# Inverse softmax sums as eight rows, spread over the partitions by DMAs, in the heads of a graph attention

**Trace summary.** How to read it: one execution, slowest core, us unless ns; L and a number is a source line. 1 busy time by engine, 2 the same in 40 slices (tenths; PEclk the granted TensorE clock), 3 DMA queues, 4 the chain that set the end, 5 groups by cost and what they waited for, 6 DMA issues and landing times. The chain is left out here.

```text
span 441.4 us, 8061 instructions; the slowest of 8 cores (438.3 to 441.4 us)
## 1 busy us (share of the span) xinstructions
PE 388.3 (88%) x3156; PEld 196.1 (44%) x3156; DVE 373.0 (85%) x559; ACT 282.3 (64%) x447; POOL 110.3 (25%) x87
## 2 busy tenths in 40 slices
PE   3999899868898999999999999997987888898773
PEld 1334655623444545445454554563773422243222
DVE  1617985499999999999999999739966999999984
ACT  2102121448877888878888878716665697999943
POOL 0624300300000101001010101000000478999960
PEclk9999999998999999999999999999799999999997
DMA  7987800140000000000000000000005000000001
GB/s 186 320 187 167 278 7 1 25 166 1 1 3 1 1 0 4 1 1 1 1 1 2 0 2 1 1 1 1 2 1 190 1 1 1 1 0 0 1 0 24
DMA packets 12340, 17.55 MB, mean 40 GB/s; under 512 B 7056, under 2 KB 8592, under 8 KB 12176
## 3 DMA queue, kind: packets, MB, share of 16 engines
q1 hardware_dynamic: 12304, 17.05, 13.4%
HBM read 16.78 MB, written 0.26 MB: 39 GB/s over the span
## 5 line engine op out<-in xcount | busy, mean ns | idle before, releaser
L769 ACT ACTIVATE l_probs<-l_probs,l_neg_max 128x1024 f32<-128x1024 f32 x64 | 73.9, 1154 | 14.7 <-DVE l_neg_max L867 14.7
L779 ACT ACTIVATE l_probs_t<-pair 128x512 f32<-128x512 f32 x124 | 67.0, 594 | 21.7 <-PE pair L582 21.6
L855 DVE TENSOR_TENSOR l_scaled_scores<-wide,adj_rows 128x1024 f32<-128x1024 f32 x64 | 77.9, 1217 | 3.4 <-PE wide L568 2.9
L867 DVE CUSTOM_DVE_ANT_0 l_probs<-l_scaled_scores,l_probs 128x1024 f32<-128x1024 f32 x64 | 77.6, 1213 | 0.0
L568 PE MATMUL wide<-l_keys,l_xt 64*128 64x512 f32 x256 | 70.1, 623 | 0.3 <-DVE l_scaled_scores L855 0.3
L596 PE MATMUL spare<-l_probs_t,xn 128*64 128x256 f32 x480 | 58.6, 386 | 0.0
L582 PEld LDWEIGHTS pair<-ident,l_probs 64*128 64x128 f32 x1008 | 37.1, 140 | 45.7 <-issue 38.6
L582 PE MATMUL pair<-ident,l_probs 64*128 64x64 f32 x1008 | 45.3, 230 | 10.8 <-ACT l_probs_t L779 6.3
L596 PEld LDWEIGHTS spare<-l_probs_t,xn 128*64 128x64 f32 x480 | 31.7, 136 | 30.2 <-issue 8.3
L862 DVE TENSOR_SCALAR l_probs<-l_scaled_scores 128x1024 f32<-128x1024 f32 x64 | 43.5, 680 | 0.0
L1645 DVE SCALAR_TENSOR_TENSOR adj_rows<-wide,l_agg_f,l_beta 128x1024 f32<-128x1024 f32 x32 | 40.8, 1276 | 1.3 <-ACT l_c_and_cbeta L1540 0.7
(11 more groups left out here) (380 smaller groups left out, 617.3 us busy)
## 6 DMA issues: line engine op xcount, KB each, us to landing
adjT<-in_adjT SPq DMA_DIRECT2D x8, 512.0 KB, 11.6
adj_rows<-in_adj SPq DMA_DIRECT2D x8, 512.0 KB, 11.2
adjT_early<-in_adjT SPq DMA_DIRECT2D x1, 2048.0 KB, 9.7
l_adjT_late<-in_adjT SPq DMA_DIRECT2D x1, 2048.0 KB, 9.0
l_w_raw<-in_weight SPq DMA_DIRECT2D x1, 1024.0 KB, 15.8
l_w_raw<-in_weight SPq DMA_DIRECT2D x2, 256.0 KB, 9.0
l_whT<-in_WhT SPq DMA_DIRECT2D x2, 256.0 KB, 16.3
l_wh<-in_Wh SPq DMA_DIRECT2D x2, 256.0 KB, 9.2
```

The costliest lines, as they stand in the source:

```text
L769: nc.scalar.activation(a.probs[q % RING][:, :], a.probs[q % RING][:, :], ACT.Exp, bias=a.neg_max[:, col:col + 1], scale=-1.0, accum_out=a. ...
L779: nc.scalar.activation(a.probs_t[n % 2][:, :, turned_columns(c, t)], half_of(k.pair, t).rearrange("p (m n) -> p m n", n=F), ACT.Copy).then ...
L855: nc.vector.tensor_tensor(by_parity(a.scaled_scores[q % 2][:, :]), by_parity(k.wide[q % 2][:, :]), adj_by_parity(q % NC), ALU.mult).then_i ...
L867: nc.vector.tensor_tensor_reduce(out=a.probs[q % RING][:, :], in0=a.scaled_scores[q % 2][:, :], in1=a.probs[q % RING][:, :], scale=-1.0, s ...
```

**Old kernel.**

- time, median of 3 runs: 442.49 us (442.17 to 443.53)
- profiled execution, its own time: 443.13 us
- its span, slowest core: 441.4 us (cores 438.3 to 441.4)
- busy over the span: PE, DVE, ACT, POOL: 388.3, 373.0, 282.3, 110.3 us
- ScalarE copy of a half, 128x512 (L779): 594 ns
- ScalarE exponential, 128x1024 (L769): 1154 ns
- GpSimd spread of the inverse sums (L961) x7: 616 ns each
- DMA queue q1: 12304 packets, 17.05 MB, 13.4% of 16 engines' span

**Reference program.**

```python
def gat_layer(x, graph, W, b):
    h = x @ W
    s = jnp.einsum('bnd,bmd->bnm', h, h) * graph
    s = jnp.where(s == 0.0, NEG_INF, s)
    a = jax.nn.softmax(s, axis=2)
    return jnp.einsum('bnm,bmd->bnd', a, h) + b
heads = jax.vmap(lambda W, b: gat_layer(flow_x, graph, W, b))(Wh, bh)
...
x = jax.nn.leaky_relu(cat, negative_slope=0.01)
out = gat_layer(x, graph, W_out, b_out)
```

**Patch.** For the first seven heads, TensorE turns `rinv` itself by one transpose into eight rows of 128, ScalarE copies those 8 x 128 values to `rinv_rows`, and SyncE issues eight DMAs (four pairs of chunks, two halves), each reading one row of 512 bytes and writing it to 64 partitions of `inv`. The context product waits for two semaphores of those DMAs. VectorE's inversion stands one step earlier than before, the sums slot on TensorE one step earlier as well, and GpSimd's spread of these heads is gone. The last head keeps its path. The diff, cut to its core:

```diff
-        slots += [(done + 1, "sums", i)] * (i < heads - 1) + [(done + 7, "mix", i)] * (i < heads - 2)
+        slots += [(done, "sums", i)] * (i < heads - 1) + [(done + 7, "mix", i)] * (i < heads - 2)
...
+    inv_spread = [sem(f"inv_spread{t}") for t in range(2)]
...
+        @block.sync
+        def _(sp):
+            if prefetch is not None:
                 sp.dma_start(k.adjT_early[:, :, :], prefetch[0:(NC - k.late_chunks) * P, :].rearrange("(c p) n -> p c n", p=P)).then_inc(k.adjT_loaded, 16)
+            for i in range(NI - 1):
+                sp.wait_ge(slot_read, slot_of["sums", i] + 1)
+                if i >= 1:
+                    sp.wait_ge(ctx_ready, i)
+                for t in range(2):
+                    for j in range(G):
+                        sp.dma_start(a.inv[tile_of(t), j * P:(j + 1) * P], a.rinv_rows[2 * j + t:2 * j + t + 1, :].unsqueeze(1).broadcast_to([1, F, P])).then_inc(inv_spread[t], 16)
...
                 elif kind == "sums":
-                    pe.wait_ge(rinv_spread, i + 1)
-                    for j in range(G):
-                        last = nc.tensor.transpose(k.bank_m[:, j * P:(j + 1) * P], a.rinv_of[:, 2 * j:2 * j + 2, :].rearrange("p t f -> p (t f)"), k.ident[:, :])
+                    pe.wait_ge(rinv_ready, i + 1)
+                    last = nc.tensor.transpose(k.bank_m[0:NC, 0:P], a.rinv[:, :], k.ident[:, :])
...
                 elif kind == "sums":
                     if i >= 1:
-                        act.wait_ge(ctx_ready, i)
-                    nc.scalar.activation(a.inv[:, :], k.bank_m, ACT.Copy).then_inc(slot_read, 1)
+                        for t in range(2):
+                            act.wait_ge(inv_spread[t], 16 * G * i)
+                    nc.scalar.activation(a.rinv_rows[:, :], k.bank_m[0:NC, 0:P], ACT.Copy).then_inc(slot_read, 1)
...
             def context(i):
 
                 dve.wait_ge(values_done, 2 * i + 2)
-                dve.wait_ge(slot_read, slot_of["sums", i] + 1)
+                for t in range(2):
+                    dve.wait_ge(inv_spread[t], 16 * G * (i + 1))
...
-                if c == 0 and i >= 1:
-                    invert_sums(i - 1)
+                if c == NC - 1 and i < NI - 1:
+                    invert_sums(i)
...
-            def spread_inverse(i):
-
-                pool.wait_ge(rinv_ready, i + 1)
-                pool.wait_ge(filled, min(NC * i + 12, ST))
-                if i >= 1:
-                    pool.wait_ge(slot_done, slot_of["sums", i - 1] + 1)
-                nc.gpsimd.tensor_copy(a.rinv_of[:, :, :], a.rinv[:, :].unsqueeze(2).broadcast_to([P, NC, F])).then_inc(rinv_spread, 1)
...
+        a.rinv_of, a.rinv_rows = sb("rinv_of", [P, NC, F]), sb("rinv_rows", [NC, P])
```

More of the change, by code:

```diff
@@ L549, in attention_pass @@
     with nc.Block() as block:
-        if prefetch is not None:
-            @block.sync
-            def _(sp):
+        @block.sync
+        def _(sp):
+            if prefetch is not None:
                 sp.dma_start(k.adjT_early[:, :, :], prefetch[0:(NC - k.late_chunks) * P, :].rearrange("(c p) n -> p c n", p=P)).then_inc(k.adjT_loaded, 16)
+            for i in range(NI - 1):
[5 more added lines that the diff above has]
+                        sp.dma_start(a.inv[tile_of(t), j * P:(j + 1) * P], a.rinv_rows[2 * j + t:2 * j + t + 1, :].unsqueeze(1).broadcast_to([1, F, P])).then_inc(inv_spread[t], 16)
         @block.tensor
@@ L697, in part_of_sums @@
             def part_of_sums(p):
-                pe.wait_ge(rinv_spread, NI + p)
+                pe.wait_ge(rinv_spread, p + 1)
                 if p == 0:
@@ L874, in invert_sums @@
                 if i >= 1:
-                    dve.wait_ge(rinv_spread, i)
+                    dve.wait_ge(slot_done, slot_of["sums", i - 1] + 1)
                 nc.vector.reciprocal(a.rinv[:, :], a.sums[:, col:col + NC]).then_inc(rinv_ready, 1)
@@ L909, in invert_part @@
                 dve.wait_ge(probs_ready, ST - G + p * G)
-                dve.wait_ge(rinv_spread, NI - 1)
+                dve.wait_ge(slot_done, slot_of["sums", NI - 2] + 1)
                 nc.vector.reciprocal(a.rinv[:, p * G:(p + 1) * G], a.sums[:, col:col + G]).then_inc(rinv_ready, 1)
@@ L953, in _ @@
             pool.wait_ge(mask_step, 7)
-            def spread_inverse(i):
-                pool.wait_ge(rinv_ready, i + 1)
-                pool.wait_ge(filled, min(NC * i + 12, ST))
-                if i >= 1:
-                    pool.wait_ge(slot_done, slot_of["sums", i - 1] + 1)
-                nc.gpsimd.tensor_copy(a.rinv_of[:, :, :], a.rinv[:, :].unsqueeze(2).broadcast_to([P, NC, F])).then_inc(rinv_spread, 1)
-            spread_inverse(0)
             for i in range(NI - 2):
-                if i + 1 < NI - 1:
-                    spread_inverse(i + 1)
                 pool.wait_ge(slot_read, slot_of["mix", i] + 1)
@@ L978, in _ @@
                 pool.wait_ge(rinv_ready, NI + p)
-                pool.wait_ge(slot_done, slot_of["sums", NI - 2] + 1)
                 nc.gpsimd.tensor_copy(a.rinv_of[:, own, :], a.rinv[:, own].unsqueeze(2).broadcast_to([P, G, F])).then_inc(rinv_spread, 1)
@@ L1242, in graph_attention @@
         a.neg_max, a.sums, a.rinv = sb("neg_max", [P, 2 * NC]), sb("sums", [P, 2 * NC]), sb("rinv", [P, NC])
-        a.rinv_of = sb("rinv_of", [P, NC, F])
+        a.rinv_of, a.rinv_rows = sb("rinv_of", [P, NC, F]), sb("rinv_rows", [NC, P])
         a.inv, a.ctx, a.leaky = sb("inv", [P, H2]), sb("ctx", [P, H2]), sb("leaky", [P, N])
```

**Outcome.** Run time went up by 2.8%.

| kernel | time, us | ratio to the kernel before of the same chip (95% interval) |
|---|---|---|
| before | 442.56 | |
| after | 455.26 (454.45 to 456.25) | 1.0279 (1.0264 to 1.0295) |

The change costs 12.7 us. The profiled execution took 455.06 us on its own, with a span of 453.4 us on core 1; the other cores' spans are 451.1 to 453.3 us.

A forecast was written before the change was run, and what follows sets the result against it. VectorE was taken to set the pace, TensorE right behind; waiting for late DMAs, less regained score waits, plus the slot's push made 0.3 us a head, 2 us over seven heads: 444.5 us, range 440.0 to 450.0.

The forecast's parts named there:

- VectorE sets the pace, so a wait of VectorE is time: Over six heads of 24.4 us each, VectorE is busy 143.3 of 146.3 us, TensorE 139.8.
- The moment at which SyncE starts, and 0.60 us for each issue: Value products end at 196.99, SyncE starts near 197.8; eighth DMA starts 4.2 us after the first.
- The other way, 0.4 us for each issue: SBUF-to-SBUF DMAs issue faster, tile there near 203.3, nothing waits: 440.0 us; faster by over 0.3% had chance 0.25.
- The landing of the last DMA, taken as 2.2 to 2.8 us from small loads: Last part of the inverse-sums tile there at 204.2 to 204.8; context product had started at 203.76 without waiting.
- the wait of 0.5 to 1.0 us a head: VectorE stands still this long at the context product, until the last part of the tile has landed.
- a landing slower by 1 us: Case of the new DMAs landing later than assumed: it would add 7 us.
- TensorE gets ahead while VectorE waits, which gives back the 0.5 us a head of waiting for scores: During VectorE's wait at the context product TensorE gains, so the 0.5 us score wait later in the head goes.
- The push by this slot: TensorE's sums slot one step earlier pushes one set of scores back by 0.1 to 0.2 us.
- the net of +0.3 us a head: Each head longer by 0.1 to 0.7 us, taken as 0.3; seven heads make 2 us, 444.5 us.
- A shorter group of transposes is worth 2 to 3 us if nothing waits for the DMAs, 440.0 us: TensorE's transposes shrink from 0.66 to perhaps 0.25 us, 0.4 us a head; VectorE loses at most 0.5 us waiting.
- The direction: Whole kernel slower by over 0.3%, chance 0.53; within 0.3% had 0.22, faster by over 0.3% had 0.25.

**Why the prediction was wrong.**

The main cause: the 128 x 512 tile of inverse sums arrives too late. In the head read closely, the last of eight DMAs has landed 8.1 us after ScalarE's copy of the eight rows and the context product starts after 8.3 us, but VectorE is ready for it after 6.5 us. Over seven heads VectorE waits 11.3 us for these DMAs (1.0 to 2.1 us each), of the 12.7 us lost. Started 1.8 us earlier relative to VectorE, the same eight DMAs left the kernel 1.0 us slower instead (442.85 against 441.85 us), and no context product waited; issued behind the same copy but into a tile that nobody reads, they gave 442.79 us.

- *VectorE sets the pace, so a wait of VectorE is time.* Right: its idle time between the first and seventh context product grew by 10.2 us, and the stretch by 10.7 us.
- *The moment at which SyncE starts, and 0.60 us for each issue.* Right to 0.3 us. The start was forecast 0.8 us behind the value products and came 0.5 us behind; the eighth issue was forecast 4.2 us after the first and came 4.5 us after it (202.4 to 206.9). VectorE came to the product 6.5 us after the copy, where 6.1 us were forecast. The other way, 0.4 us for each issue, did not come: the median was 0.58 us.
- *The landing of the last DMA, taken as 2.2 to 2.8 us from small loads.* Wrong, and the larger miss. These DMAs land after 3.3 us in the median, the eighth of the head read closely after 3.6 us. The loads it was read from had a source row for each target row; the new DMAs read one row of one partition 64 times. With 64 source rows instead, at the same size and count, they landed after 1.9 us and the kernel took 446.64 us. With two DMAs that read 2048 bytes 64 times from one row, 128 KB each, the landings were 7.0 and 10.5 us and the kernel took 480.42 us. So the wait of 0.5 to 1.0 us a head became 1.6 us. The prediction had priced a landing slower by 1 us at 7 us more, 451.5 us; the median landing came 0.5 to 1.1 us later than it assumed. The Trainium skill, page "SBUF — State Buffer", section "Door 1: The DMA port swizzle", says that four neighbouring partitions share one DMA port and gives about 27 GB/s for one port. The two rows of the 128 KB DMAs lie in partitions 0 and 1, on one port by that rule, and this case's trace agrees with the rate: these DMAs moved some 27 GB/s. By that rate of the page 32 KB would take an estimated 1.2 us at the source; the runs show 3.3 - 1.9 = 1.4 us. Whether the port or the single partition sets the rate is not shown: no run sets rows of one port against rows of different ports.
- *TensorE gets ahead while VectorE waits, which gives back the 0.5 us a head of waiting for scores.* Wrong. Outside the new wait VectorE idles as much as before: (13.2 - 10.3) / 6 = 0.5 us a head, where 10.3 us are the six context waits of that stretch (11.3 less the first, 1.0). The old wait for scores of 0.53 us is gone from the head read closely, as forecast, but one of 0.35 us stands at another product, one step after the place where the sums slot now is, as in the kernel without DMAs. The push by this slot had been put at 0.1 to 0.2 us. So the net of +0.3 us a head was +1.8 us (157.0 - 146.3 = 10.7 us in six).
- *A shorter group of transposes is worth 2 to 3 us if nothing waits for the DMAs, 440.0 us.* Wrong too. The group shrank from 0.66 to 0.27 us, as forecast. But with the DMAs taken out the kernel took 443.17 us against 441.85 us, 1.0035 of it (1.0020 to 1.0050), and with four DMAs of the eight, for which nobody waits, 442.37 us against 442.25 us. TensorE was busy 1.6 us less in six heads, and VectorE idled 0.7 us more there. So TensorE's order of work, and not its sum, decided when scores came; the slot's earlier place and the smaller group were not tried apart.
- *The direction*, slower, was right, for the reason given: a row of issues in front of the last landing. Of the two parts of the 8.3 us, a shorter row of issues alone sufficed: with four DMAs instead of eight, which issue in 2.3 us and land after the same 3.3 us, the kernel took 442.37 us, as fast as before. The faster landing alone did not: with 64 source rows nobody waited in three of seven heads, but in the other four VectorE waited 4.5 us in total and the kernel lost 4.4 us (446.64 against 442.25 us). There the eighth DMA landed after 3.3 to 3.6 us, or the row of issues took 5.7 to 6.2 us in place of 4.8. What failed is the size, by one term too small and one credit that did not come.

Contention between the DMAs and the engines had no part. With the DMAs going into an unread tile VectorE's two long instructions took 1215 and 1219 ns against 1213 and 1217 ns before. The same page of the Trainium skill, section "SBUF: two separate sides", says that engine ports and DMA ports do not contend, and that run agrees.

**What to carry to other kernels.**

To replace compute by DMAs on a path with a fixed deadline, add up the whole chain to the last landing (here 4.5 us until the eighth is issued and 3.6 us until it has landed) and hold it against the moment at which the consumer would come without waiting. Take the landing time from a transfer that reads in the same pattern, not from one of the same size; here a row spread over many partitions landed 1.4 us later than rows copied one to one. Leave room behind the median, too: one late landing or one slow issue in a row of eight was enough for a wait. If the chain is late by less than a step, start it earlier before changing it: here moving the producer ahead of 2 us of other TensorE work was enough to hide it all, and yet brought nothing over the kernel before, since the engine relieved did not set the pace.

**What the runs showed of the hardware.**

A DMA that fills 64 partitions from one row of one partition landed later here than one with a source row for each: 512 bytes by 64 landed after 3.3 us against 1.9 us with 64 source rows, and 2048 bytes by 64 after 7.0 us. Two such DMAs of 128 KB, from partitions 0 and 1, gained nothing from being in flight together: the second landed about 4 us after the first, having been issued 0.5 us behind it, and together they moved some 27 GB/s while the 16 DMA engines were 67.6% busy over the 12 us around them. So fewer and larger DMAs were slower here than more and smaller ones (480.4 against 455.3 us). SyncE needed 0.58 us in the median for each DMA of 32 KB whatever its source, and eight took 4.8 to 6.2 us. Small DMAs that landed after 1.9 us landed after up to 3.7 us in those heads in which a 16 KB packet of an instruction fetch was moved beside them (40 heads with one, 16 without, on eight cores); that the fetch is the cause is likely and not shown.
